# Dense expert stage: in-place work on PSUM banks and interleaved neighbouring groups

**Profile.** One profiled execution on the slowest core, in us unless ns is written; L12 is line 12 of the kernel. 1 busy time (PEld: TensorE's weight loads), 2 busy tenths in 40 slices (PEclk: granted clock), 3 DMA queues, 4 the chain that ended last, 5 costly groups with the idle time before them and its releaser, 6 DMA issues.

```text
span 2204.7 us, 31887 instructions
## 1 busy us (share of the span) xinstructions
PE 1898.4 (86%) x9854; PEld 1583.8 (72%) x9854; DVE 1589.9 (72%) x2416; ACT 1046.2 (47%) x1863; POOL 793.9 (36%) x732
## 2 busy tenths in 40 slices
PE   6669995895999999999999999999766995995894
PEld 3459995684777777777777777777646995784894
DVE  4847776668888888888888888888744665565574
ACT  4327773334444444454454444445333772332672
POOL 3012331435444444544543544543002222430341
PEclk8859998997999999999999999999976997995897
DMA  3035662000000000000000000030104433002453
GB/s 113 19 106 184 193 187 80 5 0 29 15 29 29 14 29 29 14 29 29 19 24 29 28 14 29 29 128 19 39 13 141 143 112 97 4 0 77 147 163 127
DMA packets 113555, 138.59 MB, mean 63 GB/s; under 512 B 15332, under 2 KB 101606, under 8 KB 113504
## 3 DMA queue, kind: packets, MB, share of 16 engines
q1 hardware_dynamic: 105952, 121.70, 17.5%
q0 software_dynamic: 7552, 16.24, 2.7%
HBM read 117.22 MB, written 24.90 MB: 64 GB/s over the span
## 4 chain that ended last, share of the span: by engine, by line
PE 66%; issue 13%; DVE 11%; ACT 4%; POOL 3%; DMA 2%; DVEq 0%; ACTq 0%; SPq 0%; another core or an unknown queue 0%; POOLq 0%
PE ps L644 34%; PE ps L836 10%; PE ps L837 9%; PE ps L838 9%; POOL sc L527 2%; PE ps L655 1%; POOL xs L523 1%; ACT ps L1352 1%; DVE h_act L1635 1%; ACT wsplit L1337 1%; DVE xs L1893 1%; DVE bn L1448 1%; DVE lnx L1441 1%; PE ps L985 1%; PE ps L1026 1%
## 5 line engine op out<-in xcount | busy, mean ns | idle before, releaser
L644 PE MATMUL ps<-h_hi,wsplit 128*128 128x512 f32 (+3 forms) x2016 | 603.7, 352 | 27.4 <-issue 24.9
L644 PEld LDWEIGHTS ps<-h_hi,wsplit 128*128 128x128 f32 x2016 | 366.8, 188 | 91.7 <-issue 45.0
L532 POOL TENSOR_TENSOR wsplit<-wraw,zero 128x256 fp32r<-128x256 f32 (+2 forms) x160 | 190.7, 1207 | 492.8 <-PE ps L838 363.9
L644 PE MATMUL ps<-h_lo,wsplit 128*128 128x512 f32 (+3 forms) x1008 | 352.4, 350 | 0.0
L1650 DVE TENSOR_TENSOR h_lo<-h,h_hi 128x512 fp32r<-128x512 f32 x256 | 304.1, 1209 | 44.7 <-ACT h_hi L1283 44.7
L1283 ACT ACTIVATE h_hi<-h 128x512 fp32r<-128x512 f32 x256 | 155.0, 629 | 293.2 <-DVE h L1646 153.7
L644 PE MATMUL ps<-xTh,wsplit 128*128 128x256 f32 (+2 forms) x992 | 260.0, 316 | 15.1 <-DVE h_lo L1845 8.7
L1270 ACT ACTIVATE lnx<-ps 128x512 f32<-128x512 f32 x384 | 207.4, 596 | 54.2 <-PE ps L838 54.0
L1845 DVE TENSOR_TENSOR h_lo<-ps,h_hi 128x256 fp32r<-128x256 f32 (+2 forms) x248 | 117.5, 474 | 156.4 <-ACT h_hi L1356 147.8
L1279 ACT ACTIVATE h_act<-h_act 128x512 f32<-128x512 f32 x192 | 121.3, 632 | 190.3 <-DVE h_act L1635 189.2
L836 PE MATMUL ps<-xTh,wsplit 128*128 128x512 f32 x512 | 204.0, 398 | 3.9 <-ACT lnx L1270 2.2
(11 more groups left out here) (284 smaller groups left out, 3709.1 us busy)
## 6 DMA issues: line engine op xcount, KB each, us to landing
wraw<-in_L_w SPq DMA_DIRECT2D x124, 512.0 KB, 3.4
wraw<-in_L_ffn_Wg SPq DMA_DIRECT2D x32, 256.0 KB, 2.9
wraw<-in_L_ffn_Wu SPq DMA_DIRECT2D x32, 256.0 KB, 3.3
wraw<-in_L_ffn_Wd SPq DMA_DIRECT2D x32, 256.0 KB, 3.7
x_tok<-lnx SPq DMA_DIRECT2D x12, 512.0 KB, 3.8
lnx<-y_tok SPq DMA_DIRECT2D x12, 512.0 KB, 5.9
y_tok<-lnx SPq DMA_DIRECT2D x3, 2048.0 KB, 14.0
wat<-in_attn SPq DMA_DIRECT2D x16, 256.0 KB, 5.1
```

The lines of the kernel that those rows point to most:

```text
L532: return pool.tensor_tensor(out_, in_, zero[:, :].to_broadcast(shape), ALU.add)
L644: return pe.matmul(out_, lhsT, rhs, start=start, stop=stop)
```

**Timings so far.**

- Time, median of 3 runs: 2197.32 us (2195.87 to 2203.53)
- Profiled execution, its own time: 2206.47 us
- Span of the profiled execution: 2204.7 us
- Mean granted TensorE clock: 0.924 (1.00 in the stretches from 800 to 1500 us)
- PE busy over the span: 1898.4 us (86%), 9854 matmuls
- DVE busy: 1589.9 us (72%)
- ACT busy: 1046.2 us (47%)
- POOL busy: 793.9 us (36%)
- Steady stretch 1100 to 1200 us: PE, DVE, ACT, POOL busy: 95.99, 83.46, 47.92, 48.90 us

**Computes.**

```python
def expert_step(acc, w):
    wg, wu, wd = w                           # (256,1024), (256,1024), (1024,256)
    h = jax.nn.silu(x @ wg) * (x @ wu)
    return (acc + h @ wd, None)
acc, _ = jax.lax.scan(expert_step, jnp.zeros_like(x), (Wg, Wu, Wd))
...
x = x + jnp.tanh(g_ffn[1]) * _L1_ffn_ref(_layernorm(x, axis=-1), L1_ffn_Wg, L1_ffn_Wu, L1_ffn_Wd)
```

**Modification.** The gate and up sums still read the bank of the running product, but the up sums are written to a PSUM bank instead of h_32 (chunks 11 and 12 in bank 4, 22 in bank 5, 21 stays in bank 3), and product, high half and low half work on that bank in place. Products g2 and g5 of the next group are issued ahead of g4 and u4 of the current one, with a semaphore of their own (p_early); the tail of a group (silu and product of chunk 21, halves of chunks 22 and 21) is issued after the start of the next group on ScalarE and VectorE. The order of products in a group becomes u2, g1, g3, u5, g6, u1, down of the first half, u3, u6, g7, down of the second half, u7, (g2 and g5 of the next), g4, u4. The last unit pair is taken out of TensorE's loop.

```diff
+        H_BANK = {"11": 4, "12": 4, "22": 5, "21": 3}
...
-                    pe.wait_ge(p_wup, 4 * (u + 1))
...
-                    product(0, 2, z, tp, True)
-                    product(0, 5, z, tp, True)
...
+                    else:
+                        pe.wait_ge(p_lo, 4 * G - 2)
                     product(1, 2, z, tp, True)
-                    product(1, 5, z, tp, True)
...
                         pe.wait_ge(p_act, 4 * G)
                     product(0, 1, z, tp, True)
+                    pe.wait_ge(p_copy, 6 * G + COPY["g5"])
+                    product(0, 3, z, tp, False)
                     if not first:
-                        pe.wait_ge(p_h, 4 * G)
+                        pe.wait_ge(p_lo, 4 * G - 1)
+                    product(1, 5, z, tp, True)
+                    pe.wait_ge(p_sum, 6 * G + SUM["g11"])
+                    product(0, 6, z, tp, False)
+                    if not first:
+                        pe.wait_ge(p_lo, 4 * G)
                     product(1, 1, z, tp, True)
...
                         for i in range(2):
                             last = down(before, 0, i)
...
                     product(1, 3, z, tp, False)
                     pe.wait_ge(p_sum, 6 * G + SUM["u11"])
                     product(1, 6, z, tp, False)
-                    if not first:
-                        pe.wait_ge(p_y, 2 * G - 1)
-                        down(before, 1, 0)
                     pe.wait_ge(p_sum, 6 * G + SUM["g12"])
                     product(0, 7, z, tp, False)
+                    if not first:
+                        pe.wait_ge(p_y, 2 * G - 1)
+                        for i in range(2):
+                            last = down(before, 1, i)
+                        last.then_inc(p_down, 1)
                     pe.wait_ge(p_sum, 6 * G + SUM["u12"])
                     product(1, 7, z, tp, False)
-                    if not first:
-                        last = down(before, 1, 1)
+                    if not end:
+                        if tp == 1:
+                            pe.wait_ge(p_wup, 4 * (u + 2))
+                        early(1 - z if tp == 1 else z, 1 - tp, fresh_next)
                     pe.wait_ge(p_sum, 6 * G + SUM["g22"])
                     product(0, 4, z, tp, False)
...
-                    act.activation(h_hi[:, SLOT[c], :], h_32[:, c in ("12", "21"), :], ACT.Copy).then_inc(p_hi, 1)
+                    act.activation(h_hi[:, SLOT[c], :], ps[:, H_BANK[c], :], ACT.Copy).then_inc(p_hi, 1)
...
-                    dst = (h_act, h_32)[m][:, c == "12", :]
+                    dst = ps[:, H_BANK[c], :] if m == 1 else h_act[:, c == "12", :]
...
-                    dve.tensor_tensor(h_32[:, z, :], h_act[:, z, :], u, ALU.mult).then_inc(p_h, 1)
+                    bank = ps[:, H_BANK[c], :]
+                    dve.tensor_tensor(bank, h_act[:, c in ("12", "21"), :], bank, ALU.mult).then_inc(p_h, 1)
...
-                    dve.tensor_tensor(h_lo[:, SLOT[c], :], h_32[:, c in ("12", "21"), :], h_hi[:, SLOT[c], :].bitcast(F32),
+                    dve.tensor_tensor(h_lo[:, SLOT[c], :], ps[:, H_BANK[c], :], h_hi[:, SLOT[c], :].bitcast(F32),
                                       ALU.subtract).then_inc(p_lo, 1)
...
-                def group(G, tp, first=False, fresh=False, x_next=False):
+                def group(G, tp, first=False, fresh=False, x_next=False, x_now=False):
                     if not first:
-                        dve.wait_ge(p_lo, 4 * G)
+                        product(G - 1, "21")
+                        lower(G - 1, "22")
...
                     add(G, "11", 0)
+                    if not first:
+                        lower(G - 1, "21")
+                    add(G, "12", 0)
                     add(G, "11", 1)
                     product(G, "11")
...
                         add_up(G - 1, 1 - tp, 0, fresh)
                     lower(G, "11")
...
```

More of the change, by code:

```diff
@@ L42 @@
 PAIRED = 2 * GT
-UP = {n: i + 1 for i, n in enumerate(("g2", "g5", "u2", "u5", "g1", "u1", "g3", "g6", "u3", "u6", "g7", "u7", "g4", "u4"))}
-COPY = {n: i + 1 for i, n in enumerate(("g2", "g5", "u2", "u5", "g3", "u3"))}
-SUM = {n: i + 1 for i, n in enumerate(("g11", "u11", "g12", "u12", "g22", "u22"))}
+UP = {n: i + 1 for i, n in enumerate(("u2", "g1", "g3", "u5", "g6", "u1", "u3", "u6", "g7", "u7", "g4", "u4"))}
+COPY = {n: i + 1 for i, n in enumerate(("g2", "g5", "u2", "g3", "u5", "u3"))}
+SUM = {n: i + 1 for i, n in enumerate(("g11", "g12", "u11", "u12", "g22", "u22"))}
 CHUNK = {n: i + 1 for i, n in enumerate(("11", "12", "22", "21"))}
@@ L230, in build @@
         p_xsum, p_xhi, p_xlo = (sem(f"p_{n}") for n in ("xsum", "xhi", "xlo"))
-        p_up, p_copy, p_sum, p_act, p_h, p_hi, p_lo, p_down, p_y = (
-            sem(f"p_{n}") for n in ("up", "copy", "sum", "act", "h", "hi", "lo", "down", "y"))
+        p_early, p_up, p_copy, p_sum, p_act, p_h, p_hi, p_lo, p_down, p_y = (
+            sem(f"p_{n}") for n in ("early", "up", "copy", "sum", "act", "h", "hi", "lo", "down", "y"))
         m_kv, m_kt, m_kblk, m_q, m_qt, m_s, m_min, m_max, m_sub, m_exp = (
@@ L250, in build @@
         SLOT = {"11": 0, "12": 1, "21": 2, "22": 3}
-        BACK = (1, 2, 4, 5, 0, 3, 1, 2)
+        BACK = (1, 2, 4, 0, 5, 3, 1, 2)
+        H_BANK = {"11": 4, "12": 4, "22": 5, "21": 3}
         def x_block(kj, tp):
@@ L541, in unit @@
                     if not start:
-                        pool.wait_ge(p_up, 28 * (u - 1))
+                        pool.wait_ge(p_up, 24 * (u - 1))
                     for k in range(KD):
@@ L837, in product @@
                     pe.matmul(o, w_hi, x_lo, start=False, stop=False, skip_group_check=True)
-                    last = pe.matmul(o, w_lo, x_hi, start=False, stop=True, skip_group_check=True)
-                    last.then_inc(p_up, 1)
-                    return last
+                    pe.matmul(o, w_lo, x_hi, start=False, stop=True, skip_group_check=True).then_inc(p_early if m == 0 and i in (2, 5) else p_up, 1)
                 def down(z, j, i):
@@ L848, in down, with early, group @@
                     return last
-                def group(u, z, tp, first=False, fresh_x=False):
+                def early(z, tp, fresh_x=False):
+                    for i, op in ((2, "21"), (5, "T1")):
+                        if fresh_x:
+                            pe.wait_ge(p_xlo, 7 * tp + X_OPS[op] + 1)
+                        product(0, i, z, tp, True)
+                def group(u, z, tp, first=False, fresh_x=False, fresh_next=False, end=False):
                     G = 2 * u + tp
                     before = 1 - z if tp == 0 else z
-                    pe.wait_ge(p_wup, 4 * (u + 1))
                     def need_x(op):
@@ L857, in need_x @@
                             pe.wait_ge(p_xlo, 7 * tp + X_OPS[op] + 1)
-                    need_x("21")
-                    product(0, 2, z, tp, True)
-                    need_x("T1")
-                    product(0, 5, z, tp, True)
                     if first:
                         pe.wait_ge(xt_done, NG * n + 3)
+                    else:
+                        pe.wait_ge(p_lo, 4 * G - 2)
                     product(1, 2, z, tp, True)
-                    product(1, 5, z, tp, True)
                     need_x("11")
@@ L869, in group @@
                     product(0, 1, z, tp, True)
+                    need_x("22")
+                    pe.wait_ge(p_copy, 6 * G + COPY["g5"])
+                    product(0, 3, z, tp, False)
                     if not first:
-                        pe.wait_ge(p_h, 4 * G)
+                        pe.wait_ge(p_lo, 4 * G - 1)
+                    product(1, 5, z, tp, True)
+                    need_x("T2")
+                    pe.wait_ge(p_sum, 6 * G + SUM["g11"])
+                    product(0, 6, z, tp, False)
+                    if not first:
+                        pe.wait_ge(p_lo, 4 * G)
                     product(1, 1, z, tp, True)
                     if not first:
[L874 to L878, removed]
+                        pe.wait_ge(p_wdown, u + tp)
                         if fresh_x:
@@ L885, in group @@
                         last.then_inc(p_down, 1)
[L886 to L891, removed]
                     pe.wait_ge(p_copy, 6 * G + COPY["u5"])
@@ L901, in group @@
                     product(0, 7, z, tp, False)
+                    if not first:
[3 more added lines that the diff above has]
+                        last.then_inc(p_down, 1)
                     pe.wait_ge(p_sum, 6 * G + SUM["u12"])
                     product(1, 7, z, tp, False)
-                    if not first:
-                        last = down(before, 1, 1)
-                        last.then_inc(p_down, 1)
+                    if not end:
+                        if tp == 1:
+                            pe.wait_ge(p_wup, 4 * (u + 2))
+                        early(1 - z if tp == 1 else z, 1 - tp, fresh_next)
                     need_x("T4")
@@ L911, in group @@
```

(109 more changed lines are left out.)

**Outcome.** The edit saved 2.6% of the run time.

The changed kernel takes 2141.77 us (median of 4 runs, 2139.52 to 2145.26) against 2199.09 us of the kernel before (2195.87 to 2203.53): a ratio of 0.9739, 95% interval 0.9715 to 0.9764, 57 us less. In the two profiled executions the dense stage, from its first product to its last, went from 1052.9 us (516.0 to 1568.9) to 994.0 us (511.9 to 1505.9), 58.9 us less. The rest of the program carries the same instructions; the spans differ by 67.2 us, and the other 8.3 us lie outside the stage, within the spread of single executions (the profiled one of before took 2206.47 us, the timed ones 2195.87 to 2203.53).

The account below looks back on a forecast made before the run. TensorE was taken to bound the dense expert stage: 16.1 us per group before, a floor of 15.2 us, 15.4 us expected with small leftovers. Saving 0.75 us x 64 = 48 us gave 2149 us, range 2135 to 2172 us.

Parts of the forecast that it names:

- the floor: Dense expert stage on TensorE: 66 matmuls 0.231 us apart make 15.2 us per group; no matmul is removed.
- some 2 us of VectorE per group: VectorE's low half falls from 1.25 us to near 0.7 us with a PSUM operand, freeing this time.
- the missing 0.9 us: Between two groups: 16.1 us measured against 15.2 us needed, claimed as TensorE's wait for VectorE's low half.
- The second attack: At the group boundary: silu, product, high and low half of chunk 21 run under the next group's products.
- 3.4 us of 4.2 us: Chunk 21's chain with four handovers, 3.4 us, fits the 18 matmuls from the end of g4 to u1, 4.2 us.
- The rival: In-place PSUM operations each 0.3 us slower; chain overruns u1, g6, u5 by over a microsecond per group; about 2215 us; slower 0.06.
- 48 us: Whole dense stage: predicted saving, 0.75 us per group times 64 groups.
- 16.1 us from 62 adds: Group time before the change: 500 us of steady state hold 62 adds into xT, two per group.

**Why the time fell, and where the prediction was right and wrong.**

The main cause is the place of one operand. Before, VectorE's low half (h minus its high part) read two SBUF tensors, and when it began inside an operation of GpSimd, which splits the expert weights in the same stage, it was held until about the end of that operation: of 256 low halves 151 began so, and all but two of them ended 0.53 to 0.57 us after GpSimd's operation. The low half took 681 ns at best, 1260 ns on average from 600 to 1400 us and 2858 ns at the longest. Four low halves per group made VectorE late, and TensorE, which bounds the stage, waited for it. With h in a PSUM bank the low half takes 680 to 692 ns, wherever GpSimd is. The runs show it in two independent ways: moving h, the up sums and the products to PSUM in the old order of work took 2147.93 us against 2203.09 us, a ratio of 0.9755 (0.9726 to 0.9784), and leaving all operands and the whole order as they were, but letting GpSimd split only 8 columns of each weight piece (so that most weights of later units stayed old), took 2146.11 us, a ratio of 0.9742 (0.9725 to 0.9758). The full change has 0.9739 (0.9715 to 0.9764).

The Trainium skill, on the page "SBUF — State Buffer", section "Who interferes with whom", states that a VectorE instruction with two SBUF inputs contends with a GpSimd instruction that reads SBUF, and that one with at most one SBUF input doesn't outside the two-port modes. The section "Summary: rules for kernel authors" of that page of the Trainium skill states that the second of the two to issue is blocked until the first ends. The traces agree: the low half that began 0.10 us after a GpSimd operation of 2.40 us ended 0.54 us after it, and with one operand in PSUM the spread was 680 to 692 ns.

Point by point, the forecast being 2149 us (2135 to 2172):

- TensorE bounds the stage, and the floor is 66 matmuls at 0.231 us, 15.2 us per group. This held: after the change 432 matmuls start in 100 us, 66 x 100 / 432 = 15.3 us, with no wait left.
- The low half would take about 0.7 us with a PSUM operand and free some 2 us of VectorE per group. This held: 1248 to 682 ns, four times per group, is 2.3 us. But the prediction took the 1.25 us for the price of SBUF operands and didn't look at GpSimd's rows; with little GpSimd work the same SBUF operands take 713 ns. A row of the kernel before, from 1000 to 1500 us, already spoke against that price: VectorE's product of two SBUF tensors took 717 ns. That the remedy, an operand in PSUM, also ended a conflict that the prediction hadn't seen is luck.
- The step that failed is "the missing 0.9 us is a wait at the boundary" between two groups. The wait there was long only at every second boundary (1.26 and 0.26 us of idle weight load), and the other loss, 0.94 us, lay in front of g7, the seventh gate product, in the middle of the other group. Both followed from a blocked VectorE, not from the place of the tail: with the order of before, both were gone once h lay in PSUM, and also once GpSimd had little to do. The very low half of 1.25 us that the prediction read at the boundary had begun inside a GpSimd operation and ended 0.55 us after it.
- The second attack, running the tail of chunk 21 under the next group's products, was counted as part of the gain. Alone, with h and the up sums back in SBUF, the new order took 2184.37 us against 2203.09 us, a ratio of 0.9916 (0.9899 to 0.9932), 19 us; on top of the PSUM operands nothing that these runs can tell, since the steady stretches with the old and the new order both show the PE fully busy (431 and 432 matmuls in 100 us).
- The tail of chunk 21 (silu, product, high and low half) must end before the up product u1 of the next group overwrites its bank; it was put at 3.4 us of 4.2 us. It fits about as said: from the start of its silu at 1199.50 to the end of its low half at 1202.98 it took 3.5 us, and u1 started 0.51 us later. The rival, operations in place 0.3 us slower each and 2215 us, didn't come: the product in place in PSUM took 694 ns and the low half 682 ns.
- The size: 48 us were forecast and the stage gave 58.9 us. The pace before was mis-sized, 16.1 us from 62 adds in a window whose ends cut the count; 406 matmuls in 100 us give 66 x 100 / 406 = 16.3 us. The pace after was 15.3, not 15.4 us. That makes 1.0 us per group instead of 0.75 (16.1 less 15.4 is 0.7; the prediction multiplied 0.75). Over 64 groups it would be 63 us, 4 us more than the stage gave; where these 4 us went isn't shown.

That the order adds nothing on top of the PSUM operands is read from the steady stretches; the two kernels weren't timed side by side, and a difference of a few microseconds at the stage's start and end (996.2 us with the old order and PSUM operands, 994.0 us with both) stays open.

**What to carry to other kernels.**

When an operation's mean duration is far above its minimum, lay its longest instances beside the timelines of the other engines before blaming its operands or its place in the order: here 681 ns at best and 2858 ns at worst pointed straight at GpSimd. If VectorE and GpSimd must work at the same time, give VectorE's two-input operations one operand in PSUM when a bank is free; that was worth 2.5% here with no change of order. Shrinking the suspected neighbour's work, with the instruction count kept, is a cheap way to price such a conflict before building the cure, although that kernel no longer computes the result.

**What the runs showed of the hardware.**

Operations of VectorE that read and write the same PSUM bank cost no more than those into SBUF: 694 ns for the product in place and 696 ns for the up sum into PSUM, beside 690 ns for the gate sum into SBUF (128x512, float32). The conflict also slowed GpSimd: its 256-column operations that form the high part of the weights (weight plus zero) took 847 ns on average before and 615 ns after the change, by form from 1000 to 1500 us (first the kernel before, then the changed one). In the kernel before, from 600 to 1400 us, its 256-column subtractions of line 550, with two SBUF inputs, took 1187 ns on average where they began inside a VectorE operation with two SBUF inputs, and 742 ns elsewhere.

```profile
L532 POOL TENSOR_TENSOR wsplit<-wraw,zero 128x256 fp32r<-128x256 f32 x45 | 37.0, 847 | 181.9 <-PE ps L838 181.9
```

```profile
L533 POOL TENSOR_TENSOR wsplit<-wraw,zero 128x256 fp32r<-128x256 f32 x45 | 26.4, 615 | 209.7 <-PE ps L839 209.7
```
